# New instruction orders on PE, ScalarE and GpSimd in a feature-interaction kernel with a dense tower

### What is the reference?

```python
# e: (2048, 16, 256), the rows of 16 tables picked by ids; Ws: (3, 16, 256); bs: (3, 16)
xk, outs = e, []
for i in range(3):
    z = jnp.einsum('bfe,bge->bfge', e, xk).reshape(B, 16 * 16, 256)
    z = jnp.swapaxes(z, 1, 2)
    z = jnp.einsum('bcl,oc->bol', z, Ws[i]) + bs[i][None, :, None]
    z = jax.nn.relu(z)
    z = jnp.sum(z, axis=-1)                         # (B, 16)
    outs.append(z)
    xk = jnp.broadcast_to(z[:, :, None], (B, 16, 256))
h = jnp.concatenate([jnp.concatenate(outs, axis=1), dense_ctx], axis=1)   # (B, 64)
h = jnp.maximum(h @ W_top1 + b_top1, 0.0)
h = jnp.maximum(h @ W_top2 + b_top2, 0.0)
y = h @ W_top3
```

### What was edited?

The chunks of the tower become 4, 3, 3, 3 and 3 tiles; the jobs of a chunk are spread over five slots in each of the three tiles after it is complete (the fourth chunk over two, with its last job behind the last tile). On ScalarE the layer sums are cut into groups of two to five activations with copies, clips and tower jobs between them, both squares are made around the copy of u, and the copies of the next tile's banks stand apart. On PE each pick sum stands behind another contraction or block of transposes, and the transposes of the next tile stand one by one between contractions. On GpSimd three of the next tile's four blocks are gathered before a tile's inner products and the fourth behind them; before, all four blocks of the tile after the next were gathered behind them.

```diff
-CHUNKS = [(0, 4), (4, 4), (8, 4), (12, 2), (14, 2)]
+CHUNKS = [(0, 4), (4, 3), (7, 3), (10, 3), (13, 3)]
+TOP_SLOTS = (
+    (None, (0, None), (1, None), (2, None), (3, None)),
+    ((4, None), (5, (0, 1)), (5, (2, 3)), None, None),
+    ((6, (0, 1)), (6, (2, 3)), None, (7, None), None),
+)
+TOP_SLOTS_LAST = (TOP_SLOTS[1][0], TOP_SLOTS[1][1], TOP_SLOTS[1][2], TOP_SLOTS[2][0], TOP_SLOTS[2][1])
+def top_slots(t):
+
+    if t == LAST:
+        return [(NCHUNK - 2, *job) for job in TOP_SLOTS_LAST]
+    slots = [None] * 5
+        at = t - (first + tiles + 1)
+        if 0 <= at < len(TOP_SLOTS):
+            slots = [(n, *job) if job else None for job in TOP_SLOTS[at]]
+    return slots
...
         def top_bank(n, j):
 
-            return (ps_misc, *ps_x, ps_misc, ps_pairs, ps_misc)[j] if n >= NCHUNK - 2 else ps_misc
+            return (ps_misc, *ps_x, ps_misc, ps_pairs, ps_misc)[j] if n == NCHUNK - 1 else ps_misc
...
-            for t in range(3):
-                gather(t)
+            gather(0, block_order(0))
+            gather(1, block_order(1))
             for t in range(1, NB):
+
+                if t + 1 < NB:
+                    gather(t + 1, block_order(t + 1)[:-1])
                 inner_products(t)
-                if t + 2 < NB:
-                    gather(t + 2)
+                if t + 1 < NB:
+                    gather(t + 1, block_order(t + 1)[-1:])
...
             def square(t, c):
                 if t and c == 0:
                     act.wait_ge(squares_done, t)
+                act.wait_ge(xt_ready, turn(t, NK - 1, c))
                 nc.scalar.activation(squares[:, c, :], xt[:, t % 2, c, :], ACT.Square).then_inc(squares_ready, 1)
...
-            def layer_sum(s, i):
+            def layer_sum(s, i, start=0, stop=HALF):
+
                 n = NZ * s + i
                 layer, half = i // 2, i % 2
-                act.wait_ge(zprods_ready, n + 1)
-                for m in range(HALF):
+                if start == 0:
+                    act.wait_ge(zprods_ready, n + 1)
+                for m in range(start, stop):
                     o = O * layer + HALF * half + m
                     z = zprods[:, n % ZRING, FF * m:FF * (m + 1)]
                     last = nc.scalar.activation(z, z, ACT.Relu, bias=bias12_sb[:, o:o + 1],
                                                 accum_out=zt[:, s, O + o:O + o + 1])
-                last.then_inc(zsummed, 1)
+                if stop == HALF:
+                    last.then_inc(zsummed, 1)
...
+            def top_slot(t, slot):
+                if top_ends(t, slot):
+                    act.wait_ge(top_loaded, 16 * NTOP)
+                    top(*top_ends(t, slot))
+
...
             for t in range(NB):
-                steps, more, jobs = t >= 1, t + 1 < NB, top_jobs(t)
+                steps, more = t >= 1, t + 1 < NB
                 if steps:
                     evacuate(t, 1, 1)
                     clip(t - 1, "C")
+                if t >= 2:
+                    layer_sum(t - 2, 3, 5)
                 evacuate(t, 3, 0)
                 evacuate(t, 3, 1)
-                if t >= 2:
-                    layer_sum(t - 2, 3)
+                square(t, 0)
                 keep_u(t)
-                square(t, 0)
+                square(t, 1)
                 keep_turned_u(t)
-                square(t, 1)
-                if steps:
-                    layer_sum(t - 1, 0)
+                if steps:
+                    layer_sum(t - 1, 0, 0, 4)
                 clip(t, "A")
                 if steps:
-                    layer_sum(t - 1, 1)
+                    layer_sum(t - 1, 0, 4)
+                clip(t, "squares")
+                if steps:
+                    layer_sum(t - 1, 1, 0, 2)
+                if more:
+                    evacuate(t + 1, 0, 0)
+                top_slot(t, 0)
+                if steps:
+                    layer_sum(t - 1, 1, 2, 5)
+                if more:
+                    evacuate(t + 1, 0, 1)
+                top_slot(t, 1)
+                if steps:
+                    layer_sum(t - 1, 1, 5)
                     keep_z(t - 1)
-                clip(t, "squares")
-                if jobs:
-                    act.wait_ge(top_loaded, 16 * NTOP)
-                early = 3 if len(jobs) > 1 else 0
-                for n, j in jobs[:early]:
-                    top(n, j)
-                if more:
-                    for k in (0, 2):
-                        for c in range(NC):
-                            evacuate(t + 1, k, c)
-                for n, j in jobs[early:]:
-                    top(n, j)
+                if more:
+                    evacuate(t + 1, 2, 0)
+                top_slot(t, 2)
                 clip(t, "B")
-                if steps:
-                    layer_sum(t - 1, 2)
+                if more:
+                    evacuate(t + 1, 2, 1)
                 clip(t, "inner")
+                if steps:
+                    layer_sum(t - 1, 2, 0, 4)
+                top_slot(t, 3)
+                if steps:
+                    layer_sum(t - 1, 2, 4)
                 if more:
                     evacuate(t + 1, 1, 0)
+                top_slot(t, 4)
+                if steps:
+                    layer_sum(t - 1, 3, 0, 5)
             clip(LAST, "C")
-            layer_sum(LAST - 1, 3)
-            for n, j in top_jobs(NB):
-                top(n, j)
+            layer_sum(LAST - 1, 3, 5)
+            top(NCHUNK - 2, NJOBS - 1)
...
             def contract_inner(t):
                 misc_free(t, "inner")
-                if top_jobs(t):
-                    n, j = top_jobs(t)[-1]
-                    pe.wait_ge(top_ready, NJOBS * n + j + 1)
+                for slot in range(3):
+                    if top_ends(t, slot):
+                        n, j = top_ends(t, slot)
+                        pe.wait_ge(top_ready, NJOBS * n + j + 1)
...
+                if behind and (parts is None or 0 in parts):
+                    pe.wait_ge(clip_ready, clipped(*behind))
+                    if NJOBS * n + j:
                         pe.wait_ge(top_ready, NJOBS * n + j)
-                        pe.wait_ge(clip_ready, clipped(LAST, "inner"))
+                elif j < 2:
+                    pe.wait_ge(top_ready, NJOBS * n + j)
...
+                if top_slots(t)[slot]:
+                    n, j, parts = top_slots(t)[slot]
+                    top(n, j, parts, behind=(t, "squares" if slot < 3 else "inner"))
...
                 if steps:
                     transposes(t, 1, 1)
                     contract(t - 1, NP - 1)
+                    transposes(t, 3, 0)
                     add_sums(t - 1, "C")
-                for c in range(NC):
-                    contract(t, c)
-                    transposes(t, 3, c)
+                    contract(t, 0)
+                else:
+                    contract(t, 0)
+                    transposes(t, 3, 0)
+                transposes(t, 3, 1)
+                contract(t, 1)
                 make_u(t)
                 contract(t, 2)
                 turn_u(t)
                 contract(t, 3)
                 contract_squares(t)
                 add_sums(t, "A")
+                if more:
+                    transposes(t + 1, 0, 0)
+                contract(t, 4)
+                add_sums(t, "squares")
                 top_slot(t, 0)
-                contract(t, 4)
+                if more:
+                    transposes(t + 1, 0, 1)
+                contract(t, 5)
                 top_slot(t, 1)
-                if more:
-                    transposes(t + 1, 0, 0)
-                contract(t, 5)
-                if more:
-                    for k, c in ((0, 1), (2, 0), (2, 1)):
-                        transposes(t + 1, k, c)
+                contract(t, 6)
+                if more:
+                    transposes(t + 1, 2, 0)
                 top_slot(t, 2)
-                add_sums(t, "squares")
+                contract(t, 7)
+                if more:
+                    transposes(t + 1, 2, 1)
+                contract_inner(t)
+                contract(t, 8)
+                add_sums(t, "B")
                 top_slot(t, 3)
-                contract(t, 6)
-                contract(t, 7)
-                contract_inner(t)
-                add_sums(t, "B")
-                contract(t, 8)
+                contract(t, 9)
                 add_sums(t, "inner")
-                contract(t, 9)
+                top_slot(t, 4)
+                if more:
+                    transposes(t + 1, 1, 0)
                 contract(t, 10)
-                if more:
-                    transposes(t + 1, 1, 0)
-            for n, j in top_jobs(NB):
-                top(n, j)
+            top(NCHUNK - 2, NJOBS - 1, behind=(LAST, "inner"))
```

More of the change, by code:

```diff
@@ L75, in clipped, with top_ends @@
     return NG * t + GROUPS.index(group) + 1
-def top_jobs(t):
-    jobs = []
+def top_slots(t):
+    if t == LAST:
+        return [(NCHUNK - 2, *job) for job in TOP_SLOTS_LAST]
+    slots = [None] * 5
```

(81 more changed lines are left out.)

### What does the profiler show before the change?

The page is one execution under the profiler, slowest core; times in us unless marked ns, Lnnn a source line. Parts: engine busy times, 40 slices in busy tenths (PEclk is TensorE's granted clock), DMA queues, the critical chain, the costliest instruction groups (busy, mean ns, idle before and its releaser), DMA issues.

```text
span 784.7 us, 10871 instructions
## 1 busy us (share of the span) xinstructions
PE 568.6 (72%) x4092; PEld 252.2 (32%) x4092; DVE 575.3 (73%) x260; ACT 473.9 (60%) x1417; POOL 450.4 (57%) x305
## 2 busy tenths in 40 slices
PE   1896868696958759597684976859587686876835
PEld 1342424242423324232332323324233242332323
DVE  1989996979795685957868488684987749778420
ACT  1437494949483574945658465574755658555664
POOL 6779796868676283863838448384674826032000
PEclk9999989899986979889797897978979699897966
DMA  5331313030303012030211202112030210000000
GB/s 138 94 102 48 91 32 94 14 94 11 98 8 100 1 48 61 12 97 1 67 41 39 70 1 76 33 40 68 1 95 14 66 42 1 2 1 1 1 0 1
DMA packets 16078, 35.42 MB, mean 45 GB/s; under 512 B 7253, under 2 KB 7639, under 8 KB 16026
## 3 DMA queue, kind: packets, MB, share of 16 engines
q0 software_dynamic: 12288, 33.57, 14.7%
q1 hardware_dynamic: 3738, 1.15, 0.7%
HBM read 34.70 MB, written 0.01 MB: 44 GB/s over the span
## 4 chain that ended last, share of the span: by engine, by line
PE 45%; ACT 41%; issue 7%; DVE 4%; POOL 2%; DMA 1%; DVEq 0%; ACTq 0%
ACT zprods L344 24%; PE ps L459 19%; PE ps L501 8%; ACT squares L304 7%; PE ps L438 7%; PE ps L552 7%; ACT relus L319 5%; DVE prods L254 4%; PE ps L544 3%; ACT xt L299 2%; POOL gathered L203 2%; ACT u_sb L334 1%; ACT u_all L325 1%; PE ps L539 1%; PE ps L510 1%
## 5 line engine op out<-in xcount | busy, mean ns | idle before, releaser
L254 DVE TENSOR_TENSOR prods<-ps,xt 128x2048 f32<-128x2048 f32 x192 | 429.7, 2282 | 157.5 <-ACT xt L299 108.9
L191 POOL TENSOR_TENSOR inner<-xt 128x3072 f32<-128x3072 f32 (+2 forms) x45 | 204.4, 4571 | 183.1 <-ACT xt L299 183.0
L203 POOL DMA_INDIRECT gathered<-in_tbl,idx x256 | 245.8, 960 | 78.3 <-issue 73.0
L344 ACT ACTIVATE zprods<-zprods,bias_sb 128x256 f32<-128x256 f32 x512 | 252.7, 504 | 2.4 <-DVE zprods L271 2.4
L459 PE MATMUL ps<-prods,w_sb 128*32 128x512 f32 x1536 | 225.2, 668 | 5.6 <-DVE prods L254 5.6
L299 ACT ACTIVATE xt<-ps 128x512 f32<-128x512 f32 x128 | 73.1, 596 | 197.7 <-PE ps L438 157.1
L271 DVE TENSOR_TENSOR zprods<-ps,u_sb 128x2048 f32<-128x2048 f32 x64 | 145.9, 2282 | 26.7 <-ACT zt L352 18.4
L501 PE MATMUL ps<-pick_sb,relus 128*128 128x16 f32 x544 | 84.6, 286 | 73.9 <-ACT relus L319 73.9
L501 PEld LDWEIGHTS ps<-pick_sb,relus 128*128 128x128 f32 x544 | 78.5, 219 | 125.7 <-ACT relus L319 109.7
L344 ACT ACTIVATION_READ_ACCUMULATOR zprods<-zprods,bias_sb 128x1 f32 x512 | 101.2, 198 | 0.0
L438 PE MATMUL ps<-ident,gathered 128*128 128x128 f32 x512 | 83.7, 301 | 22.1 <-DMA gathered<-in_tbl,idx 17.0
(11 more groups left out here) (23 smaller groups left out, 123.5 us busy)
## 6 DMA issues: line engine op xcount, KB each, us to landing
gathered<-in_tbl,idx POOLq DMA_INDIRECT x256
wt<-in_w_top SPq DMA_DIRECT2D x1, 512.0 KB, 4.8
idx<-in_ids SPq DMA_DIRECT2D x1, 128.0 KB, 2.1
zt<-in_dense SPq DMA_DIRECT2D x1, 128.0 KB, 3.7
wt<-in_w_top SPq DMA_DIRECT2D x1, 128.0 KB, 4.6
ident<-in_identity SPq DMA_DIRECT2D x1, 64.0 KB, 1.9
w_sb<-in_w SPq DMA_DIRECT2D x1, 64.0 KB, 1.8
out_y<-y SPq DMA_DIRECT2D x3, 2.0 KB
```

The lines of the kernel that those rows point to most:

```text
L191: return engine.tensor_tensor(into, x[:, :, :, 0:n], x[:, :, :, P * d:P * d + n], ALU.mult)
L203: pool.indirect_dma_start(out=gathered[:, t % 2, f, :], out_offset=None, in_=tables[f], in_offset=bass.IndirectOffsetOnAxis(ap=idx[:, F * ...
L254: nc.vector.tensor_tensor(piece(prods[:, (NP * t + n) % RING, :]), over_f(x_bank(g, c)[:, :]), over_g(columns(t, f, c)), ALU.mult).then_in ...
L344: last = nc.scalar.activation(z, z, ACT.Relu, bias=bias12_sb[:, o:o + 1], accum_out=zt[:, s, O + o:O + o + 1])
```

### How fast was the old version?

| | |
|---|---|
| median of 3 runs | 787.6 us (785.95 to 788.9) |
| profiled execution, its own time | 786.49 us |
| its span | 784.7 us |
| PE busy | 568.6 us (72%) |
| VectorE (DVE) busy | 575.3 us (73%) |
| ScalarE (ACT) busy | 473.9 us (60%) |
| GpSimd (POOL) busy | 450.4 us (57%) |
| mean granted PE clock | 0.874 |

### What did the forecast say?

The prediction took waits in fixed orders across three engines, not one full engine, to bound the tile. From 787.6 us it subtracted 62 for the tiles and 8 for the tail: about 717 us, range 692 to 764.

### Did it help?

New time over old: 0.7998, so faster.

The changed kernel takes 629.8 us, median of 4 runs (628.09 to 630.48), against 786.9 us before (785.95 to 788.9, 4 runs): a ratio of 0.7998, 95% interval 0.7973 to 0.8022. That is 157 us less; the forecast was 717 us, and the low end of its range 692. In two of the experiments further down one of the four runs fell in a slower state, over 1.5% above the fastest, and the times given for them are medians of the other three.

What follows compares the result with a forecast made beforehand.

Steps and rivals of the forecast that it cites:

- What bounds the tile: Inside a 44.6 us tile: waits in fixed orders set the period, not one full engine (VectorE 35.6, PE 32.4, ScalarE 28.6 busy).
- The gain in a tile: In the tiles: fewer PE waits and earlier VectorE columns save about 4.3 us a tile, 62 us over 14.4 tiles.
- PE's busy time taken as fixed: Inside a tile: PE is busy 32.4 of 44.6 us; the forecast's sum has no term for the clock.
- The tail: After the tiles: moving most tower jobs earlier saves about 11 us, a 384-column last chunk gives back perhaps 3, net 8.
- The way it could have ended slower: In nearly every tile: tower handoffs and queued copies make PE and ScalarE wait 2 us more, about 808 us; chance 0.09.

### Why the forecast had the cause in part and less than half of the gain

**The main cause.** Before, PE and ScalarE, each in a fixed order, waited for one another in every tile, above all for clips that ScalarE made behind whole layer sums of 4 us; VectorE starved behind them. The new orders end these waits. VectorE's waits between 60 and 700 us had been 136.4 us; in the same part of the changed kernel they are 5.3 us. A tile falls from a mean of 45.0 us (675.0 over 15) to 35.5 us (531.8 over 15), and VectorE, busy about 35.2 us a tile, is now the limit. Putting only ScalarE's whole layer sums back into the changed kernel lost 93 of the 157 us (629.8 to 722.9).

**What bounds the tile: right.** The forecast read from the profile that no engine was full (35.6, 32.4 and 28.6 us busy in 44.6) and that waits set the period. Against the 93 us of the layer sums, putting back only the tower's old grouping cost 49.5 us, only PE's old order 33 us, and only GpSimd's order 3.4 us, which is not clear of the noise. These overlap and do not add up to the 157 us.

**The gain in a tile: mis-sized, and this is the step that failed.** The forecast took 4.3 us a tile, 62 us in all, on the ground that PE's remaining waits and the tower would keep the period near 40 us. Measured were 9.5 us a tile, 143.2 us in 15: nearly all of VectorE's waits went, down to its own work. Two things were missed.

The first is one of the moves. The forecast listed layer sum 3 leaving the front of the copy of u and half of sum 0 leaving the front of clip A, but not sum 1 leaving the front of the squares' clip. Putting that one sum back in front of its clip, in the otherwise changed kernel, cost 69.5 us; sum 0 in front of clip A cost 25.0 and sum 3 in front of the copy of u 25.6 us.

The second is the tower. With its jobs left out of the tiles of both kernels the orders differ by 65.9 us (690.6 to 624.7). That is near the 62 us, but the forecast had started from a tile of 44.6 us that has tower work in it, so the agreement is in part luck. The chunks left out cost 96.1 us in the old orders and 5.1 us in the new, and the forecast counted 8 us of that, in the tail alone. It took the tower for work that stays, where most of its cost was waiting that goes: in the changed kernel eight of the ten tower tiles among these 15 run at 35.1 to 35.6 us, and the other two at 36.5 and 37.9.

**Where the tower's cost sat.** Not in its grouping alone: the kernel before with only the new chunks and slots took 775.5 us, 11 us less. In the old orders a tower job waits in PE's queue until ScalarE has clipped the squares, all of PE's later work waits behind it, and ScalarE made that clip behind the whole of layer sum 1. The grouping matters once the other orders are new: put back there alone it cost 49.5 us. In that trace VectorE waited mostly (32.9 of 46.0 us) for the result of layer sum 1, which then stood in ScalarE's queue behind tower copies; how much the grouping on PE costs by itself stays open.

**PE's busy time taken as fixed: wrong.** The forecast used PE's 32.4 us as work and did not price the clock. Behind waits of 3.44 and 2.78 us the kernel before ran PE for 15 us of one tower tile at a granted clock of 0.50, the 1.2 GHz level, where one contraction took 1.93 us instead of 1.06. Filling those waits with extra matmuls, no order changed, brought the time to 751.6 us, 35 us less. Of these, 27 us (778.5 to 751.6) came from the wait ahead of the tower, which only tower tiles have, so they belong to the tower's cost. The Trainium skill says in "TensorE: Matmul & The Clock Gate", section "HAM oscillation — how this bites in real kernels", that idle gaps on PE inside a kernel put it back to half rate; this trace agrees, with its 0.50. The clock made the old waits dearer, but there is little sign that it sets the new time: without tower work the changed kernel's tile is 35.20 us at a clock of 0.90 as at 1.00, and only two tiles, at 0.86 and 0.87, took 36.6 and 36.3 us.

**The tail: right, a little low.** Forecast were 8 us net, measured 12.6 from the start of the last product to the end. From the start of the last product to the first layer sum of the last tile the time fell from 25.0 to 7.7 us, 17.3 us, where 11 had been counted: the tower's 12 us left, and so did most of a layer sum ahead of it. From the end of the last layer sum to the end it grew from 13.6 to 18.7 us with 384 columns instead of 256, 5.1 us where 3 had been counted.

**The way it could have ended slower: not seen.** Handoffs between PE and ScalarE in nearly every tile were priced at 2 us more a tile. PE's waits for ScalarE are nearly gone (3.7 us before the pick sums and 2.6 us before the contraction of the squares in 14 tiles), and all of the tower in the tiles costs 5.1 us, so the handoffs are mostly hidden behind VectorE.

### What carries over to other kernels?

When several engines are each 60 to 75% busy, add up the busiest engine's work in one tile (here 35.2 us), take that as the period to aim at, and ask of each wait what would keep it. Here the period was nearly reached, and subtracting a share of the waits stopped too early. A long block in front of a small result that another engine's whole queue waits for can cost about its own length in every tile (here 4.6 us a tile for a block of about 4 us), so cut it up and put the small result first. Before calling optional work expensive, leave it out of both the old and the new order: its cost may belong to the order. And when a part of the old order is put back into the new one, look at what it stands in front of there: the loss may be that of the mixture.

### What did the runs show of the hardware?

Filling PE's waits with matmuls whose result nobody reads made a kernel 4.4% faster (0.9556, 0.9516 to 0.9597), though PE's busy time rose from 568.6 to 593.4 us; filling only the first of two waits brought 1.1%, and the longest kind of tower tile, where PE still idled ahead of the tower, stayed at 51.5 us. Whether still denser filling would bring the rest of the lost clock was not tried.

VectorE's product of 2048 columns, one operand from PSUM, took 2.275 to 2.293 us in every one of the 256 of a run, before and after, so also where GpSimd's own products ran beside it. The Trainium skill, "VectorE: DVE Perf Modes", in the section on the TRN2 errata, gives (N+151)/0.96 ns for a float32 tensor_tensor add, 2291 ns here; the traces agree within 0.6% (means of 2278 to 2282 ns).
